# Fourteen more matmuls of ones ahead of the first real matmul on TensorE

## The chip, the cores and the metric

The kernel runs on one Trainium2 chip, the same program on all 8 of its cores at once, each on its own two of the sixteen batch items. Cores 0 to 3 are one die, cores 4 to 7 the other. No core talks to another one. The metric is the device time in microseconds (us) of the slowest core, the median over several runs; the profile is of one execution, and its page shows that execution's slowest core.

Each core has five engines that run side by side and wait for each other by semaphores: TensorE (PE, with its weight loads as PEld), VectorE (DVE), ScalarE (ACT), GpSimd (POOL) and SyncE (SP, which here issues nearly all loads).

## The reference

One transformer-like layer on `x` of shape 16 x 64 x 512 in float32: cross attention to a context of 16 x 512 x 384, then an attention with cosine features and cumulative sums, an MLP, and a mixture of 32 experts with one expert per token. Cut to what stands around the change:

```python
q = _split_heads(x @ Wq + bq)        # x is layer-normalised
k = _split_heads(y @ Wk + bk)        # y is the context, 16 x 512 x 384
v = _split_heads(y @ Wv + bv)
scores = jnp.einsum('bhqd,bhkd->bhqk', q, k) * scale
...                                  # softmax, heads, output product
```

Matmuls that need float32 accuracy are made of three products of rounded parts: each operand is split into a high part (a rounded cast) and a low part (what the rounding left).

## The kernel before

All orders are written out by hand, one instruction list per engine; nothing is planned or moved by a scheduler. One core works on 128 tokens (two batch items of 64). The stages follow one another on TensorE: keys of item 0, queries, values, scores and softmax, the same for item 1, the output product, the cosine attention, the MLP in four groups, and the experts in eight pieces of up and eight of down.

TensorE's list begins with a wait for the tile `ones` (POOL fills it, L281), then `keep_warm(WARM_UP, 7)`: `WARM_UP` products of `ones` with itself into PSUM bank 7, whose result nobody reads. Each float32 product is two matmul instructions in the trace, so `WARM_UP` of 9 stands as 18 matmuls at L843. The later calls of `keep_warm` use `KEEP_WARM` and are the same in both kernels; bank 7 is next written by the query product.

Then come the first keys, `first_keys(k)` for the three 128-row slices k of the contraction: four high-by-high matmuls of 512 columns (L850), and eight with one low part (L855, L856). They wait for the casts of the weights `wk` and of the context `y`, which ACT makes (L333, L331) as the loads of `Wk` and `ctxT` land, and for the low parts, which DVE makes (L509). In the last slice four transposes of the normalised input (L832) stand between the matmuls; they wait for the layer norm on DVE (L530). After the keys come the query product (L957), the first values and the first scores (L889). The values need the cast of `Wv` on ACT (L372), which stands behind the first key tile's copy on ACT, and its low part on DVE.

Much later, POOL makes the low parts of the first MLP weights and of expert piece 0 (L242); when piece 0 is done, SP may issue the load of expert piece 1, for which ACT's cast (L457) waits in front of the first GELU:

```python
sp.wait_ge(*low_of_piece(0))
piece(1)
```

Of the kernel before, what the change touches and what calls it, by code (L numbers as in the profile page):

```python
# [23 lines left out]
DVE_PIECES = 3, 4, 6, 8, 10, 12, 14  # L24
HALF = slice(0, D // 2), slice(D // 2, D)
TILE_ORDER = 0, 2, 1, 3
WARM_UP, KEEP_WARM = 9, 11
EPS, COS_EPS = 1e-5, 1e-6
SCALE = float(DH) ** -0.5

# [1172 lines left out]
```

## Time and profile before

| | us |
|---|---|
| median of 3 runs | 180.97 |
| the three runs | 182.78, 180.76, 180.97 |
| the profiled execution, its own time | 182.75 |
| span of its slowest core (core 3), first to last instruction | 180.7 |
| spans of its other cores | 176.4 to 178.7 |
| TensorE busy on core 3 | 167.7 (93%) |
| ScalarE, VectorE, GpSimd busy on core 3 | 96.4, 113.5, 114.8 |

The span of a core runs from its first to its last instruction; the device time of an execution is 2.05 us longer than the span of its slowest core here (182.75 less 180.7). The profiled execution was 1.78 us above the median. A row of the profile's timeline gives the start and the duration, the engine, the line and the shape, and in brackets the idle time of the engine before it with what ended it.

### The profile page before, as it was taken

The numbers are of one execution on the slowest core, as the hardware profiler recorded it, in microseconds if no ns is written. First come the engines' busy times: TensorE is split into PE (matmuls) and PEld (weight loads), VectorE is DVE, ScalarE is ACT, GpSimd is POOL, SyncE is SP. The second block draws the span as 40 slices with busy tenths as digits, with TensorE's granted clock in tenths as the row PEclk, the third lists the DMA queues.
The fourth block names the chain that finished last, engine by engine and source line by source line (L and its number), as shares of the span: only waits on it lengthen the run. The fifth ranks groups of instructions, "written<-read, shape, count | busy, mean of one in ns | idle before, by whom it ended". The sixth has DMA issues, their size and how long they took to land.

```text
span 180.7 us, 3150 instructions; the slowest of 8 cores (176.4 to 180.7 us)
## 1 busy us (share of the span) xinstructions
PE 167.7 (93%) x1256; PEld 136.5 (76%) x1256; DVE 113.5 (63%) x217; ACT 96.4 (53%) x149; POOL 114.8 (64%) x84
## 2 busy tenths in 40 slices
PE   7499989989998999899998999988999999999893
PEld 7378946867864889776997988967868878877671
DVE  0283774533567445577958276667955999599931
ACT  2431528587499551699506659575194686740000
POOL 0010993699979992103993692991399999999200
PEclk9969999999999999999999999999999999999998
DMA  5999999503539308960156699999980897000001
GB/s 138 237 296 333 280 336 353 228 0 120 196 158 332 134 4 292 393 248 0 18 236 232 192 364 326 319 328 364 346 312 11 314 306 310 0 0 4 0 0 58
DMA packets 7118, 36.68 MB, mean 203 GB/s; under 512 B 800, under 2 KB 1312, under 8 KB 3264
## 3 DMA queue, kind: packets, MB, share of 16 engines
q1 hardware_dynamic: 6672, 35.70, 57.2%
q10 hardware_dynamic: 432, 0.79, 1.5%
q8 instruction: 10, 0.16, 0.4%
q14 instruction: 4, 0.03, 0.1%
HBM read 36.22 MB, written 0.26 MB: 202 GB/s over the span
## 4 chain that ended last, share of the span: by engine, by line
PE 59%; DVE 18%; POOL 7%; ACT 7%; DMA 6%; issue 2%; DVEq 0%
PE psum L1093 12%; PE psum L822 9%; PE psum L824 8%; PE psum L823 8%; DVE split_arena L509 8%; POOL split_arena L242 6%; PE psum L1050 4%; PE psum L901 4%; DMA plain_arena<-ctxT 3%; DMA plain_arena<-E 3%; PE psum L915 3%; PE psum L889 2%; DVE split_arena L788 2%; PE psum L856 2%; PE psum L850 2%
## 5 line engine op out<-in xcount | busy, mean ns | idle before, releaser
L242 POOL TENSOR_TENSOR split_arena<-plain_arena,split_arena 128x512 fp32r<-128x512 f32 (+1 forms) x51 | 94.0, 1876 | 24.7 <-DVE plain_arena L667 10.9
L509 DVE TENSOR_TENSOR split_arena<-plain_arena,split_arena 128x512 fp32r<-128x512 f32 (+2 forms) x26 | 43.5, 1692 | 18.8 <-ACT split_arena L331 7.7
L822 PE MATMUL psum<-split_arena 128*128 128x512 f32 (+1 forms) x120 | 45.8, 382 | 2.9 <-DVE split_arena L509 1.3
L823 PE MATMUL psum<-split_arena 128*128 128x512 f32 (+1 forms) x120 | 43.4, 362 | 0.0
L824 PE MATMUL psum<-split_arena 128*128 128x512 f32 (+1 forms) x120 | 43.4, 362 | 0.0
L457 ACT CAST split_arena<-plain_arena 128x2048 fp32r<-128x2048 f32 x16 | 30.6, 1910 | 10.8 <-PE psum L1093 5.2
L822 PEld LDWEIGHTS psum<-split_arena 128*128 128x128 f32 x120 | 22.6, 188 | 12.1 <-issue 3.2
L824 PEld LDWEIGHTS psum<-split_arena 128*128 128x128 f32 x120 | 22.6, 188 | 3.7
L823 PEld LDWEIGHTS psum<-split_arena 128*128 128x128 f32 x120 | 22.7, 189 | 2.9
L1093 PE MATMUL psum<-split_arena 128*128 128x512 f32 x96 | 23.2, 394 | 0.0
L1093 PEld LDWEIGHTS psum<-split_arena 128*128 128x128 f32 x96 | 17.7, 188 | 4.3 <-issue 0.8
L1050 PEld LDWEIGHTS psum<-plain_arena 128*128 128x128 f32 x128 | 14.7, 192 | 0.7 <-issue 0.5
L1050 PE MATMUL psum<-plain_arena 128*128 128x128 f32 x128 | 14.8, 275 | 0.3 <-ACT plain_arena L420 0.3
L246 POOL TENSOR_TENSOR rstd<-rstd,minus_half 128x1 f32<-128x1 f32 x5 | 2.8, 560 | 19.1 <-DVE rstd L525 19.1
L356 ACT ACTIVATE plain_arena<-psum,minus_max 128x512 f32<-128x512 f32 x16 | 10.8, 690 | 4.2 <-DVE minus_max L564 4.2
L788 DVE SCALAR_TENSOR_TENSOR split_arena<-psum,constant_columns,split_arena 128x256 fp32r<-128x256 f32 x32 | 13.0, 474 | 0.1
L252 POOL TENSOR_SCALAR plain_arena<-plain_arena,exp_recips 128x512 f32<-128x512 f32 x16 | 10.8, 694 | 3.4 <-DVE exp_recips L559 3.4
L843 PE MATMUL psum<-ones 128*128 128x128 f32 x76 | 11.2, 311 | 1.0 <-POOL ones L281 1.0
L843 PEld LDWEIGHTS psum<-ones 128*128 128x128 f32 x76 | 10.6, 225 | 1.0 <-POOL ones L281 1.0
L564 DVE TENSOR_REDUCE minus_max<-psum 128x1 f32<-128x512 f32 x16 | 10.1, 682 | 1.8 <-PE psum L889 1.8
L425 ACT CAST split_arena<-plain_arena 128x2048 fp32r<-128x2048 f32 x4 | 7.6, 1906 | 3.6 <-DMA plain_arena<-W 3.6
L775 DVE SCALAR_TENSOR_TENSOR plain_arena<-psum,route,plain_arena 128x128 f32<-128x128 f32 x24 | 6.7, 343 | 4.4 <-PE psum L1093 4.4
(121 smaller groups left out, 193.0 us busy)
## 6 DMA issues: line engine op xcount, KB each, us to landing
plain_arena<-E SPq DMA_DIRECT2D x16, 1024.0 KB, 8.2
plain_arena<-W SPq DMA_DIRECT2D x8, 1024.0 KB, 6.0
plain_arena<-WO SPq DMA_DIRECT2D x2, 1024.0 KB, 10.6
plain_arena<-WV SPq DMA_DIRECT2D x2, 1024.0 KB, 9.5
plain_arena<-ctxT SPq DMA_DIRECT2D x6, 256.0 KB, 9.4
plain_arena<-Wq SPq DMA_DIRECT2D x1, 1024.0 KB, 11.5
plain_arena<-Wo SPq DMA_DIRECT2D x1, 1024.0 KB, 13.5
plain_arena<-Wk ACTq DMA_DIRECT2D x3, 256.0 KB, 7.4
```

The source lines that it names most:

```text
L242: return g.tensor_tensor(dst, src, hi.bitcast(F32), ALU.subtract)
L252: g.tensor_scalar(probs[:, hp], probs[:, hp], rs[:, hp:hp + 1], 1.0, ALU.mult, ALU.mult).then_inc(S["norm_ok"], 1)
L356: a.activation(probs[:, hp], RING[hp % 4], ACT.Exp, bias=nmx[:, hp:hp + 1], accum_out=sums[:, hp:hp + 1]).then_inc(S["exp_ok"], 1)
L457: a.copy(ex[j][:, 0], ex_raw[j]).then_inc(S["ex_hi"], 1)
L509: return d.tensor_tensor(dst, src, hi.bitcast(F32), ALU.subtract)
L788: ins = d.scalar_tensor_tensor(out=hid[i % 4][:, :, e], in0=idx.unsqueeze(1).to_broadcast([P, 2, P]), scalar=enum[:, 4 * i + e:4 * i + e + 1],
L822: mm(dst, w[1], m[0], start=first, stop=False)
L823: mm(dst, w[0], m[1], start=False, stop=False)
L824: return mm(dst, w[0], m[0], start=False, stop=last)
L843: mm(bank[b][:, 0:P], ones[:], ones[:], start=True, stop=True)
L1050: ins = mm(UP[gq][:, c * P:(c + 1) * P], w1_raw[gq][:, k, c * P:(c + 1) * P], fT[:, k], start=i == 0, stop=i == KD - 1)
L1093: ins = mm(UP[i % 4], xT[:, sx, k], ex[j][:, se, k], start=se == 1 and k == 0, stop=sx == 1 and k == KD - 1)
```

## The change

One constant. `WARM_UP` goes from 9 to 16, so the first call of `keep_warm` makes 16 products, or 32 matmuls in the trace's count, where it made 9, or 18.

```diff
-WARM_UP, KEEP_WARM = 9, 11
+WARM_UP, KEEP_WARM = 16, 11
```

The helper that it feeds, and its call:

```python
def keep_warm(n, b):
    for _ in range(n):
        mm(bank[b][:, 0:P], ones[:], ones[:], start=True, stop=True)
...
pe.wait_ge(S["ones_ok"], 1)
keep_warm(WARM_UP, 7)
first_keys(0)
```

TensorE's list at its beginning, the kernel before (-) against the changed one (+); `ones` is the tile of ones, `split_arena` holds the high and low parts:

```order
 L816 UNCONDITIONAL_BRANCH
-L843 MATMUL psum<-ones 128x128 x9
+L843 MATMUL psum<-ones 128x128 x16
 L850 MATMUL psum<-split_arena 128x512 x4
 L855 MATMUL psum<-split_arena 128x512
```

Seven products are added in front of the first keys; the lists of the other four engines and the rest of TensorE's are the same.

## Rows read from the trace of the kernel before

**Rows 1.** Spans of the cores, and the mean granted TensorE clock of each.

```profile
core 0: 177.5 us, clock 1.000
core 1: 178.1 us, clock 1.000
core 2: 177.9 us, clock 1.000
core 3: 180.7 us, clock 0.988
core 4: 178.7 us, clock 0.997
...
core 6: 176.4 us, clock 0.998
core 7: 177.8 us, clock 0.990
```

**Rows 2.** Chain that ended last, core 3: start, duration, what held it.

```profile
0.73 5.87 DMA plain_arena<-ctxT
...
94.25 4.71 DMA plain_arena<-E
```

**Rows 3.** Timeline of TensorE on core 3: start, duration, line, shape, count.

```profile
1.01 4.21 PE L843 MATMUL psum<-ones 128*128 128x128 f32 x18 [1.01 <-POOL ones L281]
...
7.81 1.19 PE L850 MATMUL psum<-split_arena 128*128 128x512 f32 x4 [2.60 <-ACT split_arena L333]
...
9.92 0.63 PE L856 MATMUL psum<-split_arena 128*128 128x512 f32 x1
10.34 0.63 PE L855 MATMUL psum<-split_arena 128*128 128x512 f32 x1
...
13.41 0.40 PE L856 MATMUL psum<-split_arena 128*128 128x512 f32 x1
13.64 0.39 PE L855 MATMUL psum<-split_arena 128*128 128x512 f32 x1
...
16.83 0.60 PE L832 MATMUL psum<-constant_columns,plain_arena 128*128 128x128 f32 x4
...
24.90 1.12 PE L889 MATMUL psum<-plain_arena 32*64 32x512 f32 x16
...
70.26 2.62 PE L843 MATMUL psum<-ones 128*128 128x128 f32 x22
```

**Rows 4.** A stretch of TensorE, core 3: length, busy (count), granted clock, DMA, GB/s.

```profile
9.00:11.00 2.00, 2.00 (x7) 0.52 1.03 301
```

**Rows 5.** Timeline of TensorE on core 0.

```profile
6.61 1.21 PE L850 MATMUL psum<-split_arena 128*128 128x512 f32 x4 [1.39 <-ACT split_arena L333]
...
14.04 0.60 PE L832 MATMUL psum<-constant_columns,plain_arena 128*128 128x128 f32 x4
...
21.29 1.11 PE L889 MATMUL psum<-plain_arena 32*64 32x512 f32 x16
```

**Rows 6.** Timeline of TensorE, two rows of core 4, then one of core 7.

```profile
6.59 2.08 PE L850 MATMUL psum<-split_arena 128*128 128x512 f32 x4 [1.37 <-ACT split_arena L333]
...
15.76 0.60 PE L832 MATMUL psum<-constant_columns,plain_arena 128*128 128x128 f32 x4
...
6.57 1.21 PE L850 MATMUL psum<-split_arena 128*128 128x512 f32 x4 [1.78 <-ACT split_arena L333]
```

**Rows 7.** Timeline of TensorE on core 2.

```profile
5.39 1.19 PE L850 MATMUL psum<-split_arena 128*128 128x512 f32 x4 [0.21 <-ACT split_arena L333]
...
13.34 0.67 PE L832 MATMUL psum<-constant_columns,plain_arena 128*128 128x128 f32 x4 [0.40 <-DVE plain_arena L530]
```

**Rows 8.** Chains that ended last: one row each of cores 1, 0 and 2.

```profile
4.15 11.29 DMA plain_arena<-Wv
...
90.62 5.84 DMA plain_arena<-E
...
89.89 6.46 DMA plain_arena<-E
```

## The prediction

> **What bounds the kernel now.** I read the spans of the cores first [rows 1]. The time is that of the slowest core, and in the profiled execution this is core 3 with 180.7 us; the next are core 4 with 178.7, core 1 with 178.1 and core 2 with 177.9. The reader is to see that core 3 is alone out there, and that its mean granted clock, 0.988, is the lowest of the eight. An early change can only help the maximum as far as the second latest core lets it.
>
> Then the chain of waits on core 3 [rows 2]. It begins with the load of the context, 5.87 us from 0.73, and not with the matmuls of ones. So the block that grows stands off the path on this core: TensorE has done its 18 by 5.22 (1.01 plus 4.21) and then sits idle 2.60 us until the first keys can start at 7.81 [rows 3].
>
> Then the timeline and the stretches of the clock. The first of the core's key matmuls start 0.42 apart (9.92 to 10.34); three microseconds later the same pair starts 0.23 apart (13.41 to 13.64) [rows 3]. The granted clock was 0.52 in the stretch that holds the slow ones [rows 4], that is nearly all at the lower level, 1.2 of 2.4 GHz. TensorE had been idle for 2.60 us, and had worked for only a microsecond and a half, when it fell. Core 7 had the same after an idle time of 1.78 us, and core 4 started its keys slow outright: its first four took 2.08 us where others take 1.19 to 1.21 [rows 5 to 7]. Core 0 kept the full clock over an idle time of 1.39 us [rows 5]. So the three cores that lost clock are cores 3, 4 and 7, each with an idle time between the ones and the keys.
>
> What the loss costs is the distance from the first key matmul to the transposes: 9.02 us on core 3 (16.83 less 7.81) and 9.17 on core 4, but 7.43 on core 0 (14.04 less 6.61) [rows 3, 5, 6]. That is 1.6 us on core 3 and 1.7 on core 4.
>
> **The change, term by term.** It adds 14 matmuls on TensorE ahead of the keys, and no load, wait or other instruction.
>
> *How long they take.* At the full clock the later block of 22 took 2.62 us [rows 3], 0.119 each; at the clock of the first block 4.21/18 = 0.234 each. So the 14 take 1.7 us if the clock has risen by then, and 3.3 us at most if it has not. The block ends at 6.9, or 8.5 at the worst. A matmul starts before the one ahead has ended (0.63 long but 0.42 apart, [rows 3]), so I take 6.6 to 6.7 for the earliest start of the keys.
>
> *Late cores (the gain).* On core 3 the keys still start at 7.81, since the load sets that; the idle time ahead shrinks from 2.60 to about 0.9 us, less than the 1.39 that core 0 got through with its clock. If the clock holds, the transposes come 1.6 us earlier. From the transposes to the first scores core 3 took 8.07 us (24.90 less 16.83) and core 0 took 7.25 (21.29 less 14.04) [rows 3, 5]: another 0.8 that may follow, as it comes from work of DVE that met POOL's later. I take half, so a gain of 2.0, between 1.6 and 2.4: core 3 goes to 178.7 (178.3 to 179.1). Core 4 can start 0.1 later but at full clock: 6.7 plus 7.43 is 14.1 against 15.76, a gain of 1.6, so 177.1; if its clock rises only late in the block the keys start up to 8.5 and it stays near 178.7. Core 7 gains like core 4.
>
> *Early cores (the price).* Core 2 started its keys at 5.39 and now starts them at 6.65: 1.3 later. Of this 0.4 is hidden, because its transposes waited 0.40 for the layer norm on DVE, and they then come at 6.65 plus 7.43 = 14.1 against 13.34 [rows 7]: 0.7 later, 178.6. Core 6 is of the same kind with 176.4, and 0.7 more there is far below the maximum [rows 1]. Core 1's chain begins with the load of Wv, which landed at 15.44 [rows 8], and its delay of under a microsecond is taken up by that; were the cover gone it would cost up to 0.7. Core 0 starts at 6.61 as before.
>
> *Sum.* Of this execution the slowest cores become core 3 (178.7), core 2 (178.6) and core 1 (178.1), so 178.7 plus the 2.05 outside the span is 180.75, two microseconds under its own 182.75. But that execution was 1.78 above the median of 180.97: a median execution has about 178.9 on its slowest core, and there the floor of cores 1 and 2, 178.1 to 178.6, leaves 0.3 to 0.8. The floor plus 2.05 gives 180.15 to 180.75, and I take its middle, rounded: **180.5 us**, 0.3% under the median. What mostly goes is the scatter upward, not the median.
>
> **The rivals.**
>
> *The cores meet at the load of expert piece 1 (slower).* The change pulls the cores together, as late ones come forward and early ones go back. Later in the program each core issues the load of piece 1 when POOL is ready, and its whole landing time stands in the chain. Core 3, which came last, waited 4.71 us [rows 2]; core 0, which issued at 90.62, waited 5.84, and core 2, at 89.89, waited 6.46 [rows 8]. If core 3 comes 2 us earlier it meets them, and pays 1.1 to 1.75 more: 178.7 plus 1.75 plus 2.05 is 182.5, plus 1.1 is 181.9. It decides where the slowest core issues within about a microsecond of others. Against it: core 2 had the longest landing though core 1 and core 0 issued 0.7 later, so the order is not clear. Time 182.0, chance 0.15.
>
> The Trainium skill, in HBM Reference under Specifications (TRN2), says that the two cores of a pair share a memory domain, and that each gets about 358 GB/s when both stream instead of about 425. An estimate from this page for one load of 1024 KB is 0.46 us more, and the sum by it would be about 181.0; the differences in the rows, 1.1 and 1.75, are two to four times that, and those are what I use.
>
> *Nothing changes (the clock falls anyway).* About 0.9 us of idle time is left on core 3, and core 4 lost its clock with 1.37. If the full clock only holds without a gap, late cores keep their cost and early ones pay 0.7, while the slowest is the same late core as before: 181.0, up to 181.6. Against it stands core 0 with 1.39. Chance 0.13.
>
> *Every median run has a slowed core as its slowest (faster).* Then all of the 1.6 to 2.0 comes off 180.97: 179.0 to 179.4. For it: three of eight cores lost clock in one execution. Against it: cores 1 and 2 stood at 178.1 and 177.9 with no loss of clock, which already gives 180.0 to 180.2. Time 179.2, chance 0.22.
>
> *The forecast* has the other 0.50.
>
> **How the numbers follow.** The range reaches from the fast rival, 179.0, to the middle of the slow one, 182.1; about 0.1 is left outside on each side. One per cent is about what a measurement of this kernel can tell from no change: 179.16 and 182.78. Faster than that takes the better half and a bit of the fast rival and the tail of the forecast, 0.17; slower takes the upper end of the meeting at piece 1 and a clock that rises late on an early core, 0.07; the rest, 0.76, is within.
>
> **What would show it.** In the new profile: the block of ones with 32 matmuls that ends at 6.4 to 7.0 on most cores; full-clock spacing (0.23) of all key matmuls on every core that starts them within a microsecond of the block; 7.4 us from the first key to the transposes on all of them; spans of the eight cores closer together than the 4.3 us from 176.4 to 180.7; first scores not before 21 us anywhere. Key matmuls 0.42 apart after the block would show the gain wrong; landings of piece 1 near 6 us on most cores would show the slow rival; a block that ends after 8 us on many cores would show the price under-sized. The prediction fails as a number if the slowest core is set by a load that lands later than any here, which no count of ones can mend.

## The result, and the profile after

| | before | changed |
|---|---|---|
| runs timed together, median of 8 (us) | 189.44 | 189.06 |
| lowest and highest of them | 180.76 to 194.68 | 188.74 to 198.43 |
| ratio changed to before, 95% interval | | 1.040 (1.027 to 1.053) |
| profiled execution: time, slowest span | 182.75, 180.7 | 188.74, 186.8 |
| spans of the cores with a mean clock above 0.98, profiled | 176.4 to 180.7 | 176.1 to 178.7 |

The changed kernel came out slower than forecast, 189.06 against 180.5, and outside the range of 179.0 to 182.1. The three runs of before that the forecast was made from (180.76 to 182.78) were joined by five more of the same kernel, 184.95 and four near 194. So the plain medians of eight agree. A ratio, here and below, compares only runs that count as undisturbed, and two runs of the changed kernel (189.94 and 188.78) count so only because a pair of cores on each die had lost part of its clock; the 1.040 is therefore no price of the 14 matmuls by themselves.

What decides is in the first view, spans and mean granted clock of the cores after the change; [rows 1] are the same view of before:

```profile
core 0: 176.4 us, clock 1.000
core 1: 178.7 us, clock 1.000
core 2: 178.7 us, clock 1.000
core 3: 176.8 us, clock 1.000
...
core 5: 178.1 us, clock 1.000
core 6: 186.8 us, clock 0.908
core 7: 185.0 us, clock 0.911
```

The last two cores, a pair, are 8 us behind all others, at a clock that is neither the full one nor the half one of [rows 4]. The page of core 6 gives the clock along the span in tenths, and three stretches of its TensorE tell the level (length, busy and count, granted clock, DMA share, GB/s), here from 90 us on:

```profile
PEclk9999999999999999999998888888888888888887
...
90.00:96.00 6.00, 5.52 (x47) 1.00 0.63 231
96.00:100.00 4.00, 4.00 (x35) 0.87 0.58 182
100.00:120.00 20.00, 18.84 (x108) 0.81 0.93 285
```

The same stretch of core 0:

```profile
100.00:120.00 20.00, 19.29 (x131) 1.00 0.97 315
```

The clock of core 6 falls to 0.81 near 97 us and stays there to the end. In the same 20 us core 6 was nearly as busy as core 0, and did 108 matmuls to its 131, which is 0.82 of them. The fall came at 97.13 on one core of the pair and at 97.34 on the other. That is about 80 us after the stage that the change touches, and the level then held for about 89 us.

Where the time went in core 6 stands in the costliest groups of its page (line, engine, tile and shapes, count, busy us and mean ns of one):

```profile
L1093 PE MATMUL psum<-split_arena 128*128 128x512 f32 x96 | 26.6, 438 | 0.0
L1050 PE MATMUL psum<-plain_arena 128*128 128x128 f32 x128 | 16.9, 299 | 0.3 <-ACT plain_arena L420 0.3
```

The same groups on the page of before:

```profile
L1093 PE MATMUL psum<-split_arena 128*128 128x512 f32 x96 | 23.2, 394 | 0.0
L1050 PE MATMUL psum<-plain_arena 128*128 128x128 f32 x128 | 14.8, 275 | 0.3 <-ACT plain_arena L420 0.3
```

That is 3.4 and 2.1 us more, 5.5 of the 8.1 between this core (186.8) and the slowest core at the full clock (178.7).

Meanwhile the stage that the change touches did what it was to do. Timeline of TensorE on core 0, on core 1 and on core 5 of the changed kernel (start, duration, line, shape, count, idle time before; beside [rows 3, 5]):

```profile
1.01 5.29 PE L843 MATMUL psum<-ones 128*128 128x128 f32 x32 [1.01 <-POOL ones L281]
6.06 1.17 PE L850 MATMUL psum<-split_arena 128*128 128x512 f32 x4
...
13.43 0.60 PE L832 MATMUL psum<-constant_columns,plain_arena 128*128 128x128 f32 x4
20.56 1.11 PE L889 MATMUL psum<-plain_arena 32*64 32x512 f32 x16
```

```profile
7.59 1.20 PE L850 MATMUL psum<-split_arena 128*128 128x512 f32 x4
...
15.01 0.60 PE L832 MATMUL psum<-constant_columns,plain_arena 128*128 128x128 f32 x4
```

```profile
1.01 6.23 PE L843 MATMUL psum<-ones 128*128 128x128 f32 x32 [1.01 <-POOL ones L281]
7.43 1.20 PE L850 MATMUL psum<-split_arena 128*128 128x512 f32 x4 [0.18 <-ACT split_arena L333]
8.46 0.40 PE L855 MATMUL psum<-split_arena 128*128 128x512 f32 x1
8.70 0.40 PE L856 MATMUL psum<-split_arena 128*128 128x512 f32 x1
```

All eight cores ran every key matmul at the full clock (on core 5, 8.46 to 8.70: 0.24 apart), and none lost it there, as cores 3 and 7 had, or began its keys without it, as core 4 had. From the first key to the transposes it is 7.37 on core 0 (13.43 less 6.06) and 7.42 on core 1.

All eight runs of the changed kernel had at least one pair of cores (0-1, 2-3, 4-5 or 6-7) at a mean clock near 0.91; the one of 198.43 had all four pairs below the full clock, three near 0.91 and one at 0.819. The cores that kept the full clock had spans of 177.6 in the mean and 180.1 at most.

### The profile page after: what moved, and what is told of

Read it like the earlier page. It is cut to its first block, busy times and chain, and to the rows that moved or that the text cites. A ratio compares the mean times of both kernels' runs of the same rounds, so it can differ in the third digit from the quotient of the medians.

```text
span 186.8 us, 3178 instructions; the slowest of 8 cores (176.1 to 186.8 us)
## 1 busy us (share of the span) xinstructions
PE 177.6 (95%) x1270; PEld 147.5 (79%) x1270; DVE 108.5 (58%) x217; ACT 96.5 (52%) x149; POOL 108.8 (58%) x84
## 4 chain that ended last, share of the span: by engine, by line
PE 75%; POOL 6%; DMA 6%; DVE 5%; ACT 5%; issue 1%; DVEq 0%
PE psum L1093 14%; PE psum L822 12%; PE psum L824 12%; PE psum L823 11%; POOL split_arena L242 5%; PE psum L1050 5%; PE psum L901 4%; DMA plain_arena<-E 3%; DMA plain_arena<-ctxT 3%; PE psum L915 2%; PE psum L889 2%; PE psum L957 2%; PE psum L850 2%; ACT plain_arena L356 1%; PE psum L856 1%; PE psum L855 1%
## 5 line engine op out<-in xcount | busy, mean ns | idle before, releaser
L242 POOL TENSOR_TENSOR split_arena<-plain_arena,split_arena 128x512 fp32r<-128x512 f32 (+1 forms) x51 | 89.1, 1785 | 30.3 <-ACT split_arena L457 13.2
L509 DVE TENSOR_TENSOR split_arena<-plain_arena,split_arena 128x512 fp32r<-128x512 f32 (+2 forms) x26 | 38.3, 1493 | 22.6 <-ACT split_arena L475 9.2
L822 PE MATMUL psum<-split_arena 128*128 128x512 f32 (+1 forms) x120 | 47.4, 395 | 1.9 <-DVE split_arena L509 1.2
L824 PE MATMUL psum<-split_arena 128*128 128x512 f32 (+1 forms) x120 | 45.5, 379 | 0.0
L823 PE MATMUL psum<-split_arena 128*128 128x512 f32 (+1 forms) x120 | 45.5, 379 | 0.0
L457 ACT CAST split_arena<-plain_arena 128x2048 fp32r<-128x2048 f32 x16 | 30.5, 1907 | 16.8 <-PE psum L1093 8.1
L822 PEld LDWEIGHTS psum<-split_arena 128*128 128x128 f32 x120 | 24.2, 202 | 9.4 <-issue 3.2
L824 PEld LDWEIGHTS psum<-split_arena 128*128 128x128 f32 x120 | 24.2, 202 | 3.8
L823 PEld LDWEIGHTS psum<-split_arena 128*128 128x128 f32 x120 | 24.3, 202 | 3.2
L1093 PE MATMUL psum<-split_arena 128*128 128x512 f32 x96 | 26.6, 438 | 0.0
L1093 PEld LDWEIGHTS psum<-split_arena 128*128 128x128 f32 x96 | 20.7, 219 | 4.8 <-issue 0.9
L1050 PEld LDWEIGHTS psum<-plain_arena 128*128 128x128 f32 x128 | 16.7, 214 | 0.7 <-issue 0.5
L1050 PE MATMUL psum<-plain_arena 128*128 128x128 f32 x128 | 16.9, 299 | 0.3 <-ACT plain_arena L420 0.3
L843 PEld LDWEIGHTS psum<-ones 128*128 128x128 f32 x90 | 12.5, 224 | 1.0 <-POOL ones L281 1.0
L901 PE MATMUL psum<-constant_columns,plain_arena 128*128 128x128 f32 x64 | 8.6, 277 | 0.6 <-POOL plain_arena L252 0.6
```

What stands on the lines that cost most here:

```text
L242: return g.tensor_tensor(dst, src, hi.bitcast(F32), ALU.subtract)
L457: a.copy(ex[j][:, 0], ex_raw[j]).then_inc(S["ex_hi"], 1)
L509: return d.tensor_tensor(dst, src, hi.bitcast(F32), ALU.subtract)
L822: mm(dst, w[1], m[0], start=first, stop=False)
L823: mm(dst, w[0], m[1], start=False, stop=False)
L824: return mm(dst, w[0], m[0], start=False, stop=last)
```

## The experiments

**Counting.** I call a pair of cores *lowered* in a run when both of its cores have a mean granted clock below 0.95. There are two kinds: near 0.84, spans near 192, a run of about 195 us ("early": in the eight such pairs that were profiled the clock falls at 11 to 14 us); and near 0.91, spans of 185 to 188, a run of about 189 ("late": near 97 us in the one that was profiled). A pair counts as early with a mean below 0.88, else as late; nearly all lie at one of the two values, a few at 0.82, 0.89 or 0.94. A pair that fell early is at the lower clock when a late fall would come, so it is not counted as late. No run had a lone lowered core. Each kernel is judged by how many of its pairs were lowered, against the other kernels of the same group of runs (the "call" of the expectations), which ran on the same chip in turns; group 1, group 2 and groups 3 and 4 were on three different chips.

**Theories.** A: the longer block of ones brings the lowering. B: it belongs to the chip and the moment, and the change only met it. C: it comes when both cores of a pair run their keys at the full clock early on, whatever gave them that clock. The expectations of the later groups set further variants beside these, each in its own words.

### Group 1: how many ones

Nothing changed, the kernel before once more:

> The kernel of before, unchanged, timed beside the others on one chip, so that the span and the granted clock of every core of its runs are seen. Theory A (the 14 added matmuls bring the lower clock): no core's mean granted clock below 0.98, slowest spans 178 to 181 us, times 180.5 to 185. Theory B (the lower clock comes with the chip and the moment, whatever the first block): pairs of cores at a mean clock of about 0.91 here too, spans of 185 to 187 us on them, times 188 to 195.

Four of 8 runs had a lowered pair, 6 pairs early and 1 late of 32; of the eleven further runs of the same kernel in this group ten had one, 15 pairs early of 44. The four runs without were 181.15 to 183.69.

```diff
-WARM_UP, KEEP_WARM = 9, 11
+WARM_UP, KEEP_WARM = 16, 11
```

> The changed kernel again. Theory A: at least one pair of cores at a mean clock near 0.91 in every run, times 188.5 to 190, 4% above the kernel before on this chip. Theory B: the same share of lowered pairs as the kernel before has in the same call, ratio 0.99 to 1.01. Both: the cores that keep their clock have spans of 176 to 179.5 us.

All 7 runs were lowered, 23 pairs of 28, all early; median 195.44. Spans and clocks of the profiled run:

```profile
core 0: 191.9 us, clock 0.843
core 1: 192.6 us, clock 0.843
core 2: 192.4 us, clock 0.841
core 3: 192.4 us, clock 0.843
core 4: 178.4 us, clock 0.998
core 5: 177.0 us, clock 1.000
core 6: 192.6 us, clock 0.845
core 7: 192.0 us, clock 0.845
```

And stretches of TensorE on core 0 of it, then two on core 5:

```profile
10.00:14.00 4.00, 4.00 (x20) 0.94 0.98 311
14.00:30.00 16.00, 16.00 (x102) 0.81 0.98 320
150.00:172.00 22.00, 22.00 (x89) 0.81 0.37 119
172.00:190.00 18.00, 16.82 (x77) 0.98 0.00 1
```

```profile
14.00:30.00 16.00, 15.93 (x108) 1.00 1.01 312
150.00:172.00 22.00, 21.19 (x95) 1.00 0.00 1
```

The pair is the unit: cores 0-1, 2-3 and 6-7 fell and cores 4-5, on the die of the last, did not. The two of a pair fell about 0.21 us apart (12.82 and 12.61, 12.52 and 12.73, 13.87 and 14.09, each on its own core's time), and were held down equally long: 160.98 us on cores 0 to 3, 159.16 on 6 and 7. The level is the 0.81 of the changed kernel's profile, and full clock came back near 173 us while the kernel still ran. In all eight early pairs that were profiled (here, in e3 and in e6) it held for 159 to 162 us. It costs 14 us: 192.6 against 178.4.

The Trainium skill (TensorE: Matmul & The Clock Gate, Part 1: The HAM clock gate) tells of a peak-current limiter that takes a whole die to 13/16 of the clock once a third core of that die runs dense matmuls. 13/16 is 0.8125, and the trace agrees with the level; it does not agree with the whole die, since cores 4 and 5 kept 1.00 here beside 6 and 7, and there the measurement decides.

```diff
-WARM_UP, KEEP_WARM = 9, 11
+WARM_UP, KEEP_WARM = 12, 11
```

> 24 matmuls of ones (12 products), half-way. Theory A: fewer lowered pairs than with 32, times between 181 and 189. Theory B: as before. Spans of undisturbed cores 176 to 180 us, since an idle time of about 2 us on late cores may still lose the clock in the keys.

All 6 runs were lowered, 20 pairs of 24; median 194.9.

```diff
-WARM_UP, KEEP_WARM = 9, 11
+WARM_UP, KEEP_WARM = 23, 11
```

> 46 matmuls of ones (23 products): the block ends at 8 to 9 us, so every core starts its keys as the block ends and none sooner. Theory A: more lowered pairs than with 32, times 189 to 198. Theory B: the same share as the kernel before in this call; undisturbed cores have spans of 178 to 180.5 us, 1.5 more than with 32, as keys start at 8.0 to 8.5 instead of 6.6.

Five of 7 runs, 7 pairs early and 2 late of 28; median 196.37, the two runs without 183.71 and 184.04. So more ones than 32 did not lower more, but fewer pairs. Theory A in its plain form, the more ones the surer, fails at its last step: the share of early pairs goes from 21 of 76 (18 ones, e1 with the other runs of before) to 20 of 24 and 23 of 28, and then back to 7 of 28. B is not excluded by this group: the kernel before had a lowered pair in 14 of its 19 runs.

### Group 2: no ones, few ones, late keys

```diff
-WARM_UP, KEEP_WARM = 9, 11
+WARM_UP, KEEP_WARM = 0, 11
```

> No matmuls of ones at the beginning. Theory C (a pair of cores falls to the 0.81 level when both its cores run their keys at the full clock; more ones makes that commoner): every core begins its keys at the lower level of the clock, no or nearly no pair at a mean clock of 0.84, undisturbed spans 178 to 182 us, times 182 to 185, faster by 5% than the kernel before wherever that has a lowered pair. Theory B (the chip and the moment decide): as many lowered pairs as the kernel before has in this call, times 194 to 196.

None of 12 runs, none of 48 pairs; all within 182.24 to 183.75, median 183.05. The kernel before, in the same group, had a lowered pair in 11 of 23 runs (15 pairs of 92) and a median of 185.49. The ratio is 1.0056 (1.001 to 1.0103), against the seven fastest of its twelve runs without a lowered pair; against the mean of all twelve it is 1.0025. Timeline of TensorE on core 0 of this kernel:

```profile
5.88 2.05 PE L850 MATMUL psum<-split_arena 128*128 128x512 f32 x4 [5.88 <-ACT split_arena L333]
...
8.15 0.63 PE L856 MATMUL psum<-split_arena 128*128 128x512 f32 x1
8.58 0.63 PE L855 MATMUL psum<-split_arena 128*128 128x512 f32 x1
...
12.36 0.39 PE L856 MATMUL psum<-split_arena 128*128 128x512 f32 x1
12.58 0.39 PE L855 MATMUL psum<-split_arena 128*128 128x512 f32 x1
```

Its keys begin at half the clock (0.43 apart, later 0.22). This costs at the start, and nothing like 14 us follows.

```diff
-WARM_UP, KEEP_WARM = 9, 11
+WARM_UP, KEEP_WARM = 16, 11
```

> The changed kernel once more, at another place in the order. Theory C: again about four pairs in five at 0.84, more than the kernel before in the same call, times 194.5 to 196. Theory B: the share of the kernel before.

All 8 runs, 15 pairs early of 32; median 195.13. With e5 this is the clearest comparison of the study: same chip, same group, 8 of 8 against 0 of 12.

```diff
-WARM_UP, KEEP_WARM = 9, 11
+WARM_UP, KEEP_WARM = 4, 11
```

> 8 matmuls of ones (4 products), which end near 3 us. Theory C: the clock is at the lower level when the keys begin on most cores, few lowered pairs, fewer than with 18; times 182 to 185 in most runs. Theory B: the share of the kernel before.

One of 12 runs (199.35), 2 pairs of 48; median 182.64, ratio 1.0055 (1.0002 to 1.0108).

```diff
             keep_warm(WARM_UP, 7)
+            pe.wait_ge(S["y0_lo"], 2)
             first_keys(0)
```

> 18 matmuls of ones as before, and the first keys wait for the second low part of the context (y0_lo at 2), so TensorE idles until 8 to 9 us on every core and the keys start later, together, but with the clock lost. Theory C: hardly any lowered pair although the keys start as late as with 46 ones; undisturbed spans 180 to 183 us. Theory D (what counts is only that the keys of the cores start late or together): lowered pairs as with 46 ones or more, a third and up.

None of 6 runs, none of 24 pairs, with the 18 ones of before; median 184.63, ratio 1.0154 (1.0091 to 1.0217). Timeline of TensorE on core 4:

```profile
1.01 3.64 PE L843 MATMUL psum<-ones 128*128 128x128 f32 x18 [1.01 <-POOL ones L281]
7.45 2.08 PE L850 MATMUL psum<-split_arena 128*128 128x512 f32 x4 [2.79 <-DVE split_arena L509]
```

The ones are there, but the keys come after an idle time of 2.79 us and run at half the clock, as on the other seven cores (first four in 1.89 to 2.08 us). In these few runs the 18 ones alone did not bring the fall; the clock that the keys have, or when they run, must come into it. That the keys start late or together (theory D) does not suffice either. B falls with this group for the share of runs: four kernels in turns on one chip gave 0 of 12, 1 of 12, 0 of 6 and 8 of 8.

### Group 3: what in the block, and when

```diff
+            g.memset(zeros[:], 0.0).then_inc(S["zeros_ok"], 1)
...
+            pe.wait_ge(S["zeros_ok"], 1)
+            for _ in range(WARM_UP):
+                mm(bank[7][:, 0:P], zeros[:], zeros[:], start=True, stop=True)
             pe.wait_ge(S["ones_ok"], 1)
-            keep_warm(WARM_UP, 7)
             first_keys(0)
```

with `WARM_UP` at 16.

> The 32 matmuls at the beginning multiply a tile of zeros instead of the tile of ones (one more memset on GpSimd). Theory C (the pair falls because both cores run their keys at the full clock): as with 32 ones, half to four fifths of the pairs at a mean clock of 0.84, times 194 to 196, since the clock at the keys is the same. Theory G (the work of the block itself counts): clearly fewer lowered pairs than with ones, times near 181 in some runs.

Four of 6 runs, 7 pairs of 24, all late; median 189.15, the two runs without 181.82 and 183.05. In this group the kernel before had 4 of 11 runs and 4 pairs of 44 (two early, two late), median 183.48.

```diff
-WARM_UP, KEEP_WARM = 9, 11
+WARM_UP, KEEP_WARM = 32, 11
```

> 64 matmuls of ones: the block ends near 10 us, so the keys run from 10.1 to 17.5 us at the full clock, when the casts on ScalarE and the low parts on VectorE for the keys are done (by 11.6). Theory E (both cores' keys at the full clock beside the casts and low parts): next to no lowered pair, times 183 to 185, undisturbed spans 180.5 to 182. Theory C: as many as with 46 ones, about one pair in three, or more.

Two of 6 runs, 4 pairs of 24, late; median 186.06. Its keys start at 9.57 to 11.04, all at the full clock, and the runs without a lowered pair are 1.0117 (1.0058 to 1.0177) of before: that is what a block costs that ends after the loads.

```diff
-WARM_UP, KEEP_WARM = 9, 11
+WARM_UP, KEEP_WARM = 16, 11
...
             first_keys(0)
+            pe.wait_ge(S["y0_lo"], KC)
             first_keys(1)
```

> 32 ones, and the keys' second slice waits for all three low parts of the context (y0_lo at 3), a pause of about 1.0 to 1.8 us on TensorE near 9.5 us that leaves the clock up on most cores. Theory E: fewer lowered pairs than with 32 ones, a quarter or less, since the second and third slice then run with DVE idle. Theory C: about the same as with 32 ones. Undisturbed spans 178.5 to 181.

Two of 6 runs, 2 pairs of 24, late; median 183.4. The pause differs from core to core; core 0 stood idle 1.67 us ahead of its keys, and kept the full clock.

```diff
-WARM_UP, KEEP_WARM = 9, 11
+WARM_UP, KEEP_WARM = 6, 11
```

> 12 matmuls of ones, ending near 4 us. Theory C: the clock is down when the keys begin on most cores, few lowered pairs (under one in ten), times 181.5 to 183.5 in nearly all runs; the median below that of the kernel before on any chip where that has lowered pairs. Theory B (the chip and the moment alone): the share of the kernel before.

None of 6 runs; median 183.27, ratio 0.9997 (0.9959 to 1.0035). Seven of its eight profiled cores began their keys at half the clock (first four in 1.96 to 2.08 us). The eighth, core 1, had the full clock behind an idle time of 1.90 us, though its 12 ones had run at half of it:

```profile
5.83 1.19 PE L850 MATMUL psum<-split_arena 128*128 128x512 f32 x4 [1.90 <-ACT split_arena L333]
```

### Group 4: the close ones again

Four of the kernels above, with more runs on the same chip as group 3. The kernel before had 7 of 22 runs, 8 pairs of 88 (four early, four late), median 183.70.

The changed kernel, 32 ones:

> The changed kernel as the measure for the three beside it, on one chip. Theory C: more lowered pairs than the kernel before in this call; nearly every run has one, times 188.5 to 196. Theory B: the share of the kernel before.

Six of 8 runs, 10 pairs of 32, all late; median 189.52. The two without were 181.58 and 184.36. In the latter core 2 lost its clock all the same. Its TensorE there, first the later row of the timeline, then the stretch:

```profile
11.66 1.57 PE L850 MATMUL psum<-split_arena 128*128 128x512 f32 x4 [1.77 <-ACT split_arena L333]
```

```profile
12.00:14.00 2.00, 2.00 (x7) 0.57 0.97 307
```

A later slice of the keys came late, with an idle time of 1.77 us in front of it, and the clock fell as on core 3 of before [rows 3, 4]. The longer block does not reach that place.

32 zeros, as in group 3:

> The block of zeros again, now beside the block of ones. Theory C (the keys at the full clock count): as many lowered pairs as with 32 ones in this call, within a factor of 1.5. Theory G (the work of the block itself counts): less than half as many, and about as many as with 18 ones.

Five of 7 runs, 3 pairs early and 4 late of 28; median 188.51, the others 180.75 and 181.56. No difference between zeros and ones is seen: 7 of 28 against 10 of 32, and with group 3 it is 14 of 52 for zeros. So the fall, early or late, does not need a block of ones. The Trainium skill (the same page and section) says that all-zero or all-ones operands do not trip the limiter. The runs agree in so far as zeros in place of ones made no difference; no block with other data was run.

32 ones and the pause, as in group 3:

> 32 ones and the pause ahead of the second slice, beside the kernel with 32 and no pause. Theory E (keys at the full clock beside the casts and low parts): less than half the lowered pairs of 32 ones in this call. Theory C in its plain form: as many.

Six of 12 runs, 9 pairs of 48, late; median 187.02, ratio of the others 0.999 (0.992 to 1.0061). The pause is there: timeline of core 0, the keys of the second slice.

```profile
11.09 1.21 PE L850 MATMUL psum<-split_arena 128*128 128x512 f32 x4 [0.71 <-DVE split_arena L509]
```

With 0.19 of the pairs against 0.31 it may help a little, or not at all. Theory E is not settled by this or by e10: on this chip 32 ones had no early pair either.

12 ones, as in group 3:

> 12 ones, beside both kernels. Theory C: no or nearly no lowered pair, times 182 to 184 in every run, its median below those of 18 and of 32 ones in this call by as much as these have lowered pairs; against undisturbed runs of 18 ones 0.99 to 1.01.

Four of 13 runs, 5 pairs of 52, all late; median 183.38, ratio of the others 1.0024 (0.9968 to 1.008).

### What the counts say together

| kernel | runs with a lowered pair | pairs lowered, early + late | of pairs |
|---|---|---|---|
| 0 ones | 0 of 12 | 0 + 0 | 48 |
| 8 ones | 1 of 12 | 1 + 1 | 48 |
| 18 ones, keys wait | 0 of 6 | 0 + 0 | 24 |
| 12 ones | 4 of 19 | 0 + 5 | 76 |
| 18 ones (before) | 36 of 75 | 42 + 7 | 300 |
| 24 ones | 6 of 6 | 20 + 0 | 24 |
| 32 ones, groups 1, 2, 4 | 21 of 23 | 38 + 10 | 92 |
| 32 ones, pause | 8 of 18 | 0 + 11 | 72 |
| 32 zeros | 9 of 13 | 3 + 11 | 52 |
| 46 ones | 5 of 7 | 7 + 2 | 28 |
| 64 ones | 2 of 6 | 0 + 4 | 24 |

The table mixes three chips, which differ: before alone had 21 of 76 pairs early on the first, 15 of 92 on the second and 6 of 132 on the third. So only kernels of one group are compared. In groups 1 and 2 it is the early fall that grows with 24 and 32 ones and is gone with 0 ones or late keys. In groups 3 and 4 the early fall is rare for all, and 32 ones have the late one more often (10 pairs of 32 against 4 of 88), while 12 ones have no early one and as many late ones as before. In the profiles, nine pairs were lowered (three in e2, four in e3, one in e6, one of the changed kernel), and all 18 cores started the second slice of their keys within 3.21 us of the first, that is at the full clock from nearly the beginning; the cores of e5, e7 and e8 took 4.28 us and more. No profile showed a pair lowered with a core that had run its keys at half the clock. The profiles are one execution for each kernel, so this stands beside the counts, not in their place.

So C is supported, though not proved, as a condition of the early fall, by e5, e7, e8, e6 and e3; the clock of the keys is known for the profiled runs alone. It is not enough: in e6 three other pairs had both cores' keys at the full clock and kept it. And it does not rule the late one: e16 has 5 late pairs of 52, where before in its group had 4 late of 88.

**What stays open.** What exactly makes a pair fall, out of those with fast keys; why 46 and 64 ones lower fewer pairs than 32, with keys just as fast but later; and what happens near 97 us. For the late fall I only know that 32 ones have it more often than 18 on the same chip (10 pairs of 32 against 4 of 88). What TensorE did just before does not tell the lowered pair apart: from 94 to 97 us it was fully busy at the full clock with 29 matmuls on cores 6 and 7 of the changed kernel, and so it was on cores 0 to 4, which kept the clock.

## Why the prediction was wrong

**The step that failed is the sum.** It takes the new slowest core of the early stage, adds the 2.05 outside the span, and with that holds the rest of the program as it was: the clock of all that follows the keys was taken at full. In the prediction the clock has two levels, the full one and the half one of [rows 4], and the only way to lose it is an idle time ahead of the keys. None of the rivals has a third level. The runs showed 0.81, on pairs of cores, for 89 or 160 us of the program, at 8 us (178.7 to 186.8 in the changed profile) or 14 us (178.4 to 192.6 in e2). The largest gain or price of a step in the sum was 2.0.

**Nor were the three runs what before does.** The prediction took 180.97 as what a median execution takes, and argued with 1.78 us of scatter. Of the 75 runs of before in the four groups 36 had a lowered pair. The 32 ones raised that share to 29 of 31, the eight runs of the result among them; they did not make the effect. Where they fell beside before on one chip, the medians were 195.13 against 185.49 and 189.52 against 183.70, so the kernel is slower by 5% and 3% there; next to a before that was itself lowered in most runs (group 1: 195.44 against 194.61), or that had four of eight runs near 194 (the result), by almost nothing.

**Point by point.**

- *The block of ones.* Forecast to end between 6.4 and 7.0 on most cores. Three cores did (6.60 to 6.85), two ended just before (6.25 and 6.30), three later (7.24 to 7.47). The worst case of 8.5 did not occur, but the 6.9 was no lower bound: the sum took the first 18 at the half clock (4.21) and 1.7 for the rest, 5.9 in all, and the 32 took 5.24 and 5.29 on cores 4 and 0, so there the clock rose within the first 18. The value taken was low for the three whose block took 6.23 to 6.46. Missed by half a microsecond there.
- *The late cores' gain.* Full-clock keys on all eight cores, and 7.35 to 7.67 us from the first key to the transposes, as forecast. But the case was not put to the test here: no core came late, core 3 started its keys at 6.36 and not at 7.81, and the longest idle time behind the block was 0.18 us (core 5). In e6 core 7 kept its clock over 1.01 us. The argument by length, "less than the 1.39 that core 0 got through", was weak: keys ran at the full clock behind 1.67 (e11) and 1.90 (e12) too, and lost it behind 1.77 (e13). Nor does anything show that core 4 of before had a clock to lose over its 1.37 us: its 18 ones took 4.21, all at the half clock, and its keys began at half. The rival in which the clock falls anyway is out in this execution, though e13's core 2 shows that it still occurs.
- *The early cores' price.* Core 2 starts its keys at 7.17 instead of 5.39, 1.8 later and not 1.3; its span is 178.7, for which 178.6 stood in the sum. Core 1 starts its keys at 7.59 instead of 5.69 and its first scores at 22.14 instead of 21.26, and came out at 178.7, 0.6 above before: of a delay of 1.9, not the "under a microsecond" of the forecast, about 1.0 was gone by the first scores, and 0.6 reached the span.
- *The floor.* The cores at the full clock end at 178.7, where the forecast had 178.1 to 178.7. Without the lowered pair that execution would have been about 178.7 plus 2.05, 180.75: this is worked out, and no run. Four runs of zeros with no lowered pair (180.75 to 183.05) and two of 32 ones (181.58 and 184.36) bear out the size and the large scatter; the ratio for e9 was 0.9959 (0.9908 to 1.0009), from two such runs.
- *First scores.* "Not before 21 us anywhere" missed on cores 0, 3 and 4, at 20.51 to 20.99.
- *The spread of the spans.* 2.6 us among the six cores at the full clock, as forecast; 10.7 with the pair.
- *The cores meeting at piece 1.* Not what decided. Landing of the load on cores 0, 2 and 6 of the changed kernel, from the chain of each (start, duration):

```profile
89.92 4.91 DMA plain_arena<-E
```

```profile
90.95 6.16 DMA plain_arena<-E
```

```profile
90.63 6.40 DMA plain_arena<-E
```

They differ by 1.5 us, as 1.75 before [rows 2, 8]. Core 2, with 6.16, ended at 178.7 together with core 1; and core 6, with the longest, lost its 8 us to the clock after the load had landed.

**A better version?** Not shown. Twelve ones had a median of 183.38 against 183.70 before in one group and 183.27 against 183.48 in the other, eight 182.64 against 185.49, none 183.05 against 185.49. These medians gain by having fewer lowered pairs; against runs of before without one, the ratios are 0.9997 to 1.0056, the same or a little slower.

## What to carry to other kernels

Before adding TensorE work, or clock, to the start of a kernel that all cores run, look for a third level of the granted clock in many runs, and price a clock that falls for the rest of the program: here it outweighed every term of the early stage. Three runs do not show how often it happens, since the same kernel had it in 36 runs of 75. And a warm-up is worth only what the idle time behind it saves: with none at all the kernel lost 0.6% (0.1 to 1.0) against runs of before without a lowered pair, and no pair was lowered in its 12 runs.

## What the runs showed of the hardware

- A third level of the granted clock, 0.81, which takes two neighbouring cores (0-1, 2-3, 4-5, 6-7) about 0.21 us apart and can leave the other pair of the die at 1.00 (e2, cores 4 and 5).
- In the profiles it set in at 11 to 14 us (eight pairs) or near 97 us (one pair). In the eight it held for 159 to 162 us and went back to 1.00 at 173 to 174 us with the kernel still running.
- How often it comes differed from chip to chip: for the same kernel 21 of 76, 15 of 92 and 6 of 132 pairs early.
- An idle time of 1.77 us ahead of a slice of the keys cost a core its clock also after 32 ones (e13), as 1.78 and 2.60 had after 18 [rows 3, 6]. But behind 0.71 (e15), 1.39 [rows 5], 1.67 (e11) and 1.90 (e12) the keys ran at the full clock, so the length of the idle time alone does not decide.
